# Sine product of the rotation split between VectorE and GpSimd, with separate issue orders for the first and last head group

### Which function is being tuned?

```python
xn = _layernorm(x, axis=-1)
q = xn @ dequant(q_codes, q_scales)      # 32 heads x 128
k = xn @ dequant(k_codes, k_scales)      # 8 heads x 128
v = xn @ dequant(v_codes, v_scales)
q, k = rope(q), rope(k)                  # re = xe*cos - xo*sin; ro = xo*cos + xe*sin
scores = einsum(q, k) * HD ** -0.5 + causal
out = softmax(scores) @ v
s = out @ dequant(o_codes, o_scales)
h = gelu(xn @ inter_w + inter_b)
g = silu(h @ output_w + output_b)
return x + s * g
```

### Which lines change?

GpSimd makes the sine product of the tiles K0, Q1, Q3, Q4 and Q6 of every group; VectorE keeps the other five. The one semaphore of the sine product becomes two, one for each engine, and `wait_sine` picks the right one. The call lists of all engines and of the DMA queue are rewritten: the first and the last groups have lists of their own, and the order inside the loop that is left for the middle groups is altered too. In the first group `scales_of_second_half` now stands ahead of the first `add_partial`, and `transpose_x` 4 to 7 stand earlier among the projections. In the last group the four `ffn2(7, 1, ...)` stand between `attend(7, 3, 0)` and `attend(7, 3, 1)`; before, three of them stood ahead of the first and the fourth between the two. No other arithmetic is changed.

```diff
+SINES_ON_POOL = ["K0", "Q1", "Q3", "Q4", "Q6"]
+SINES = [[t for t in TILES if t not in SINES_ON_POOL], SINES_ON_POOL]
...
-        sin_done, cos_done, rope_done = sem("sin_done"), sem("cos_done"), sem("rope_done")
+        cos_done, rope_done = sem("cos_done"), sem("rope_done")
+        sin_done = [sem("sin_done_vector"), sem("sin_done_pool")]
...
+        def wait_sine(engine, n):
+
+            if n >= 0:
+                g, name = n // len(TILES), TILES[n % len(TILES)]
+                by = 1 if name in SINES_ON_POOL else 0
+                engine.wait_ge(sin_done[by], len(SINES[by]) * g + SINES[by].index(name) + 1)
...
+            def rope_sin_product(g, name):
+                if not exists(g):
+                    return
+                n = tile(g, name)
+                pool.wait_ge(swap_landed[n % SLOTS], 32 * (n // SLOTS) + 32)
+                nc.gpsimd.tensor_tensor(rope_sin[:, n % SLOTS, :], rope_sin[:, n % SLOTS, :], sin_t, ALU.mult
+                                        ).then_inc(sin_done[1], 1)
...
-                pool.wait_ge(sin_done, n + 1)
+                wait_sine(pool, n)
...
+            for turn in range(2, 7):
+                rot_lo(turn - 1, "Q2")
+                rope_sin_product(turn - 1, "Q3")
+                rope_sum(turn - 1, "Q3")
+                scale_b(turn - 1, 3)
+                rot_lo(turn - 1, "Q3")
+                split_lo_b(turn - 1, 0)
+                rope_cos(turn - 1, "K1")
+                split_lo_b(turn - 1, 1)
+                split_lo_b(turn - 1, 2)
+                split_lo_b(turn - 1, 3)
+                rope_cos(turn - 1, "Q4")
+                rope_sum(turn - 1, "K1")
+                rope_sin_product(turn - 1, "Q4")
...
-                after(act, sin_done, n - SLOTS + 1)
+                wait_sine(act, n - SLOTS)
...
-                                        ).then_inc(sin_done, 1)
+                                        ).then_inc(sin_done[0], 1)
...
+            scales_of_second_half(0)
+
+
+            add_partial(0, "K0", 1)
+            add_partial(0, "K0", 2)
+            add_partial(0, "K0", 3)
+            split_lo_w1(-1, 0)
+            add_partial(0, "Q0", 1)
+            add_partial(0, "Q0", 2)
+            add_partial(0, "Q0", 3)
+            xT_lo(0, 4)
+            add_partial(0, "Q1", 1)
+            split_lo_w1(-1, 1)
+            add_partial(0, "Q1", 2)
+            add_partial(0, "Q1", 3)
+            split_lo_w1(-1, 2)
+            add_partial(0, "Q2", 1)
+            add_partial(0, "Q2", 2)
+            rope_sin_product(0, "Q0")
+            add_partial(0, "Q2", 3)
+            xT_lo(0, 5)
+            add_partial(0, "Q3", 1)
+            add_partial(0, "Q3", 2)
+            add_partial(0, "Q3", 3)
+            xT_lo(0, 6)
+            split_lo_w1(-1, 3)
+            xT_lo(0, 7)
+            mask_max(0, 0, 0)
+            mask_max(0, 0, 1)
+
...
-            for turn in range(10):
-                ffn1(turn - 1, 0, 0, 1)
+            project(0, "K0", 0)
+            project(0, "K0", 1)
+            project(0, "K0", 2)
+            transpose_x(0, 4)
+            project(0, "K0", 3)
+            project(0, "Q0", 0)
+            project(0, "Q0", 1)
+            project(0, "Q0", 2)
+            transpose_x(0, 5)
+            project(0, "Q0", 3)
+            project(0, "Q1", 0)
+            project(0, "Q1", 1)
+            project(0, "Q1", 2)
+            transpose_x(0, 6)
+            project(0, "Q1", 3)
+            project(0, "Q2", 0)
+            project(0, "Q2", 1)
+            project(0, "Q2", 2)
+            project(0, "Q2", 3)
+            project(0, "Q3", 0)
+            project(0, "Q3", 1)
+            project(0, "Q3", 2)
+            transpose_x(0, 7)
+            project(0, "Q3", 3)
+            project_v(0, 0)
+            scores(0, 0, 0)
+            scores(0, 0, 1)
+            project_v(0, 1)
+            ffn1(0, 0, 0, 0)
+            ffn1(0, 0, 0, 1)
+            ffn1(0, 0, 1, 0)
+            ffn1(0, 0, 1, 1)
+
+            project(0, "K1", 0)
...
+            project_o(7, 2, 0, 0)
+            project_o(7, 2, 0, 1)
+            project_o(7, 2, 1, 0)
+            project_o(7, 2, 1, 1)
+
+            attend(7, 3, 0)
+            ffn2(7, 1, 0, 0)
+            ffn2(7, 1, 0, 1)
+            ffn2(7, 1, 1, 0)
+            ffn2(7, 1, 1, 1)
+            attend(7, 3, 1)
+            project_o(7, 3, 0, 0)
+            project_o(7, 3, 0, 1)
+            project_o(7, 3, 1, 0)
+            project_o(7, 3, 1, 1)
...
```

More of the change, by code:

```diff
@@ L512, in _ @@
+            rope_cos(7, "Q7")
+            rope_sum(7, "Q7")
+            rot_lo(7, "Q6")
+            rot_lo(7, "Q7")
         @block.scalar
@@ new lines, in _ @@
+            rot_hi(2, "K0")
+            split_hi_w1(1, 1)
+            exps(1, 3, 2)
+            split_hi_w1(1, 2)
+            h_split_hi(1, 1, 1)
+            first_partial(2, "Q2")
+            rot_hi(2, "Q0")
+            split_hi_v(2)
+            first_partial(2, "Q3")
+            exps(1, 3, 3)
+            read_b(2, 3)
+            prob_hi(1, 3, 2)
+            rot_hi(2, "Q1")
+            prob_hi(1, 3, 3)
+            for turn in range(3, 6):
+                split_hi_w1(turn - 2, 3)
+                exps(turn - 1, 0, 0)
@@ new lines, in _ @@
+            scores(0, 1, 2)
+            project(0, "Q5", 0)
+            project(0, "Q5", 1)
+            project(0, "Q5", 2)
+            project_o(0, 0, 0, 0)
+            project(0, "Q5", 3)
+            scores(0, 1, 3)
+            project(0, "Q6", 0)
+            attend(0, 0, 1)
+            project(0, "Q6", 1)
+            project(0, "Q6", 2)
+            project(0, "Q6", 3)
+            project(0, "Q7", 0)
+            project_o(0, 0, 0, 1)
+            project(0, "Q7", 1)
+            project(0, "Q7", 2)
@@ new lines, in _ @@
+            scores(0, 2, 0)
+            project_o(0, 0, 1, 0)
+            project_o(0, 0, 1, 1)
+            project(0, "Q7", 3)
+            ffn1(0, 1, 0, 0)
+            scores(0, 2, 1)
+            ffn1(0, 1, 0, 1)
+            attend(0, 1, 0)
+            ffn1(0, 1, 1, 0)
+            ffn1(0, 1, 1, 1)
+            ffn2(0, 0, 0, 0)
+            ffn2(0, 0, 0, 1)
+            project(1, "K0", 0)
+            scores(0, 2, 2)
+            project(1, "K0", 1)
+            attend(0, 1, 1)
+            ffn2(0, 0, 1, 0)
@@ new lines, in _ @@
+            project(1, "K0", 2)
+            project(1, "K0", 3)
+            scores(0, 2, 3)
+            ffn2(0, 0, 1, 1)
+            project(1, "Q0", 0)
+            scores(0, 3, 0)
+            project(1, "Q0", 1)
+            scores(0, 3, 1)
+            project(1, "Q0", 2)
+            project_o(0, 1, 0, 0)
+            project_o(0, 1, 0, 1)
+            project(1, "Q0", 3)
+            project(1, "Q1", 0)
+            attend(0, 2, 0)
+            project_o(0, 1, 1, 0)
+            project(1, "Q1", 1)
@@ new lines, in _ @@
+            scores(1, 0, 0)
+            project(1, "Q3", 2)
+            ffn2(0, 1, 0, 0)
+            project(1, "Q3", 3)
+            project_v(1, 0)
+            scores(1, 0, 1)
+            project_v(1, 1)
+            attend(0, 3, 0)
+            ffn2(0, 1, 0, 1)
+            scores(1, 0, 2)
+            ffn1(1, 0, 0, 0)
+            ffn1(1, 0, 0, 1)
+            ffn2(0, 1, 1, 0)
+            ffn2(0, 1, 1, 1)
+            attend(0, 3, 1)
+            scores(1, 0, 3)
+            scores(1, 1, 0)
@@ new lines, in _ @@
+            project_o(0, 3, 0, 0)
+            ffn1(1, 0, 1, 0)
+            ffn1(1, 0, 1, 1)
+            scores(1, 1, 1)
+            project(1, "K1", 0)
+            project_o(0, 3, 0, 1)
+            project(1, "K1", 1)
+            scores(1, 1, 2)
+            project(1, "K1", 2)
+            project_o(0, 3, 1, 0)
+            project(1, "K1", 3)
+            project(1, "Q4", 0)
+            attend(1, 0, 0)
+            project(1, "Q4", 1)
+            project(1, "Q4", 2)
+            project_o(0, 3, 1, 1)
@@ new lines, in _ @@
+            project(1, "Q4", 3)
+            project(1, "Q5", 0)
+            attend(1, 0, 1)
+            project(1, "Q5", 1)
+            project_o(1, 0, 0, 0)
+            project(1, "Q5", 2)
+            project_o(1, 0, 0, 1)
+            project(1, "Q5", 3)
+            scores(1, 1, 3)
+            project(1, "Q6", 0)
+            project_o(1, 0, 1, 0)
+            project(1, "Q6", 1)
+            project_o(1, 0, 1, 1)
+            project(1, "Q6", 2)
+            project(1, "Q6", 3)
+            ffn2(1, 0, 0, 0)
@@ new lines, in _ @@
+            project(1, "Q7", 0)
+            ffn2(1, 0, 0, 1)
+            scores(1, 2, 0)
+            project(1, "Q7", 1)
+            project(1, "Q7", 2)
+            ffn2(1, 0, 1, 0)
+            project(1, "Q7", 3)
+            ffn1(1, 1, 0, 0)
+            scores(1, 2, 1)
+            ffn1(1, 1, 0, 1)
+            ffn1(1, 1, 1, 0)
+            ffn1(1, 1, 1, 1)
+            attend(1, 1, 0)
+            project(2, "K0", 0)
+            scores(1, 2, 2)
+            ffn2(1, 0, 1, 1)
+            project(2, "K0", 1)
```

(183 more changed lines are left out.)

1879 lines of the change are left out of this document (1539 added, 340 removed).

### What does the profiler show before the change?

The page is one execution under the profiler, slowest core; times in us unless marked ns, Lnnn a source line. Parts: engine busy times, 40 slices in busy tenths (PEclk is TensorE's granted clock), DMA queues, the critical chain, the costliest instruction groups (busy, mean ns, idle before and its releaser), DMA issues.

```text
span 719.8 us, 14582 instructions
## 1 busy us (share of the span) xinstructions
PE 668.1 (93%) x4512; PEld 385.7 (54%) x4512; DVE 634.6 (88%) x1518; ACT 504.7 (70%) x1308; POOL 418.0 (58%) x332
## 2 busy tenths in 40 slices
PE   2878999999999899999999999999999999999975
PEld 2263555746466464855456464665547455574632
DVE  5799989798999989788998998879999998879977
ACT  3578596767869497675867678685976858686761
POOL 2695737486375745767274773848368573748500
PEclk9999999999999999999999999999999999999999
DMA  9447634584356733656356842647345762328425
GB/s 328 158 119 197 166 63 94 121 208 100 89 141 161 198 77 80 154 143 144 73 131 157 205 92 64 148 110 195 79 111 143 202 148 60 86 40 210 69 44 140
DMA packets 139276, 94.38 MB, mean 131 GB/s; under 512 B 105920, under 2 KB 106176, under 8 KB 139200
## 3 DMA queue, kind: packets, MB, share of 16 engines
q1 hardware_dynamic: 139056, 93.38, 53.3%
q10 hardware_dynamic: 144, 0.07, 0.0%
HBM read 45.18 MB, written 2.10 MB: 66 GB/s over the span
## 4 chain that ended last, share of the span: by engine, by line
PE 47%; DVE 26%; issue 9%; ACT 8%; POOL 5%; DMA 3%; SPq 1%; POOLq 0%; ACTq 0%; DVEq 0%
DVE part L867 8%; PE ps_proj L1168 6%; PE ps_proj L1169 5%; PE ps_o L1263 5%; PE ps_o L1265 5%; PE ps_o L1264 5%; DVE rope_sin L875 4%; DVE prob L914 3%; PE ps_proj L1149 3%; PE ps_proj L1151 3%; PE ps_proj L1150 3%; POOL rot L439 3%; DVE w_lo L944 2%; ACT prob L634 2%; DMA rope_sin<-part 2%
## 5 line engine op out<-in xcount | busy, mean ns | idle before, releaser
L431 POOL TENSOR_TENSOR rot<-part,const 128x512 f32<-128x512 f32 x80 | 113.0, 1416 | 90.3 <-DVE part L867 90.3
L867 DVE SCALAR_TENSOR_TENSOR part<-ps_proj,q_scale,part 128x512 f32<-128x512 f32 x192 | 143.1, 746 | 13.4 <-PE ps_proj L1169 9.6
L439 POOL TENSOR_TENSOR rot<-rot,rope_sin 128x512 f32<-128x512 f32 x80 | 103.6, 1296 | 46.8 <-DVE rope_sin L875 46.8
L1168 PE MATMUL ps_proj<-xnT_hi,wq_code 128*128 128x512 f16 x256 | 98.2, 384 | 5.8 <-DVE part L867 4.8
L914 DVE SCALAR_TENSOR_TENSOR prob<-ps_s,rowinv,prob 128x128 f16<-128x128 f32 (+1 forms) x256 | 93.4, 410 | 11.0 <-ACT prob L634 10.2
L1263 PE MATMUL ps_o<-wb_hi,aT_hi 128*128 128x512 f16 x256 | 97.9, 382 | 3.3 <-DVE acc L937 1.7
L1169 PE MATMUL ps_proj<-xnT_lo,wq_code 128*128 128x512 f16 x256 | 97.7, 382 | 0.0
L1264 PE MATMUL ps_o<-wb_lo,aT_hi 128*128 128x512 f16 x256 | 97.6, 381 | 0.0
L1265 PE MATMUL ps_o<-wb_hi,aT_lo 128*128 128x512 f16 x256 | 97.5, 381 | 0.0
L607 ACT ACTIVATE qT_hi<-rot 128x512 f16<-128x512 f32 x64 | 40.5, 633 | 68.7 <-POOL rot L439 68.2
L451 POOL TENSOR_TENSOR qT_lo<-rot,qT_hi 128x512 f16<-128x512 f32 x64 | 78.9, 1236 | 14.1 <-ACT qT_hi L607 14.1
(11 more groups left out here) (112 smaller groups left out, 1822.8 us busy)
## 6 DMA issues: line engine op xcount, KB each, us to landing
code_ring<-codes SPq DMA_DIRECT2D x80, 256.0 KB, 3.4
rope_sin<-part SPq DMA_DIRECT2D x160, 128.0 KB, 2.3
scale_buf<-scales SPq DMA_DIRECT2D x40, 256.0 KB, 5.2
w_stage<-w SPq DMA_DIRECT2D x32, 256.0 KB, 3.0
yacc<-x SPq DMA_DIRECT2D x4, 512.0 KB, 5.5
pT<-prob SPq DMA_TRANSPOSE x64, 3.7
scale_buf<-x SPq DMA_DIRECT2D x1, 1024.0 KB, 5.7
b_stage<-x SPq DMA_DIRECT2D x1, 1024.0 KB, 6.1
```

The source lines that it names most:

```text
L431: nc.gpsimd.tensor_tensor(rot[:, n % SLOTS, :], part[:, n % SLOTS, :], cos_t, ALU.mult).then_inc(cos_done, 1)
L439: nc.gpsimd.tensor_tensor(rot[:, n % SLOTS, :], rot[:, n % SLOTS, :], rope_sin[:, n % SLOTS, :], ALU.add).then_inc(rope_done, 1)
L867: nc.vector.scalar_tensor_tensor(out=part[:, n % SLOTS, :], in0=ps_proj[k % 2][:, :], scalar=scale, in1=part[:, n % SLOTS, :], op0=ALU.mul ...
L1168: nc.tensor.matmul(ps_proj[k % 2][:, :], w, xnT_hi[:, k, tokens], start=True, stop=False)
```

### What were the times without the change?

| quantity | before |
|---|---|
| time, median of 3 (range) | 718.21 us (717.5 to 719.09) |
| profiled execution, its own time | 721.68 us |
| its span | 719.8 us |
| mean granted TensorE clock | 0.995 |
| TensorE (PE) busy | 668.1 us (93%) |
| VectorE (DVE) busy | 634.6 us (88%) |
| ScalarE (ACT) busy | 504.7 us (70%) |
| GpSimd (POOL) busy | 418.0 us (58%) |

### What happened to the run time?

The edit saved 1.6% of the run time.

The kernel took 706.73 us (median of 4, 706.49 to 707.98) against 718.65 us before (median of 4, 717.50 to 719.93). The ratio is 0.9837, 95% interval 0.9816 to 0.9858: 11.9 us faster. The profiled execution after took 706.49 us, like its median; the one before took 721.68 us, 3.0 us above its median.

The account below looks back on a forecast made before the run. TensorE was taken to bound the middle of the kernel, with VectorE close behind. Gains of 5 us (middle), 2 (start) and 3 (end) sum to 10 us, giving 708 us, in 699 to 718 with 8 chances in 10.

Parts of the forecast that it names:

- the middle: Seven middle windows: relieving VectorE of sine products recovers a third to a half of TensorE's 12 us visible idle, 5 us.
- the start: From 36 to 60 us, TensorE idle 6.0 us: two fewer sine products on VectorE and a reordered first group give perhaps 2 us.
- the end: Before the last attend: most of the second half's ffn2 work fills TensorE's wait on a 4.97 us probabilities transpose, 3 us.
- VectorE's saving: Across the groups: 40 sine products of 1051 ns leave VectorE, 42 us in all, about 5.3 us per group.
- GpSimd's own cost: Across the groups: each moved sine product takes about 1296 ns on GpSimd, adding 6.5 us per group.
- The named risk: Tile-to-scores path: in-order GpSimd's sine product adds latency, costing 13 us and giving 721 us; slower had chance 0.11.

### Why was the prediction right in its total and wrong in its terms?

The main cause is the order written for the first group, together with the split: 8.0 us of the gain are there when TensorE has done the first eighth of its work, and with only the order of the first one and a half groups put back to the old one the same stretch took 9.9 us longer. Next comes the order of the last group, up to 5.3 us. The kernel went from 718.65 to 706.73 us; 708 us was forecast, in 699 to 718. That the total came out so close is in part luck, as a term that was too large and one that was far too small made up for each other.

- **Direction and size were right.** The forecast gain of 10 us stands against 11.9 us measured. But its three terms were 5 us for the middle, 2 for the start and 3 for the end. By TensorE's progress through the same work (cut at 80, 160 and 560 of 641 us of its own work), the traces give 3.3, 8.0 and 4.2 us (some 3 us of these 15.5 belong to a profiled execution of before that was slower than its median).
- **The start was under-sized, 2 us against 8.** It was read from one window (36 to 60 us), in which TensorE had 6 us idle; that window itself gained 3.1 us. The gain begins earlier: with two transposes of x behind the first projections, these start at 15.60 instead of 19.39 us; and an idle stretch of 1.60 us, behind which TensorE ran at the 1.2 GHz level up to 33 us, is gone. Order and split need each other here. TensorE reaches 80 us of its work at 116.5 us in the old order without the split, 118.6 us with it, at 112.4 and 113.6 us in the new order without the split (two placements of the product), and at 108.5 to 108.8 us in all five kernels that have both. So the split costs 2 us in the old order and is worth 4 to 5 us in the new, as far as these placements tell: without it, VectorE stood 3.0 and 5.9 us for swaps in that stretch, and TensorE ran some 3 us at half rate (granted clock 0.50 at 31 to 33 and at 45 to 47 us), which costs up to 1.7 us.
- **The end came out near its size, but its reason was misread.** The forecast said that ffn2 fills a hole of 4.97 us, the last transpose of probabilities. Those 4.97 us are the transpose's length; TensorE worked through most of it before too and stood only 1.94 us ahead of the last attend, and 2.10 us ahead of an earlier one. After has neither wait. The whole order of the last group is worth up to 5.3 us by a run of its own (712.00 us with the old one, some 2 us of which can be the price of changing orders there). Moving the ffn2 calls into the hole, with a few calls beside them and the transposes at the start, gave 724.57 us: TensorE then stood 5.23 us ahead of the attend in front of the hole. In the new list the last scores are computed ahead of four output projections and the work is dealt out anew on all engines; which of these moves brings the gain isn't shown.
- **The step that failed is the middle: VectorE's relief does not carry the gain.** It was taken that 42 us less on VectorE would give back a third to half of TensorE's 12 us of idle time. The split alone in the old order made the kernel slower, 721.74 against 718.50 us. With the middle groups in the old order, taking the split out of groups 2 to 6 changed 721.65 to 719.90 us. From 160 to 560 us of its work TensorE needs 422.8 us before, 419.8 after, and 420.8 to 422.0 in the four kernels with the old order there, split or not. It is not that VectorE kept nobody waiting: of TensorE's 11.3 us of idle time in that stretch before, 8.8 ended with VectorE. But most of what the relief takes off there comes back as waits for GpSimd: with the split alone, the waits that ended with VectorE fell from 8.8 to 6.0 us, and those that ended with GpSimd rose from 0.3 to 2.9.
- **VectorE's saving was over-sized too.** It is 29 us less busy, not 42. The mean of 1051 ns did not hold for the products that were moved: in the trace of before they took 951 ns in the mean, 38 us in all, and the 40 that stayed 1150 ns. Those that stayed take 1220 ns now, 3 us more in all, and the low halves of the ffn's hidden tiles (`hT_lo`) take 33.4 us instead of 27.2. In both traces the product is short when GpSimd is idle beside it for over nine tenths of its time: 680 ns before (10 of 80) and 692 ns after (5 of 40); all others took 1104 and 1295 ns in the mean. The Trainium skill, "GPSIMD Engine Reference", section "1. Specifications", says that GpSimd's SBUF interfaces are shared with VectorE, with contention for instructions that have two SBUF inputs; the traces agree with that, by these means. GpSimd's own cost was right: 1327 ns against the 1296 ns taken.
- **The named risk was real.** GpSimd's product lengthens the path from tile to scores: TensorE's wait for the low half of q rose from 0.9 to 8.3 us with the split alone, and is 6.3 us in the kernel after. The 13 us named as its price did not come, as the whole loss of the split alone was 3.2 us.
- **What stays open.** With all products on VectorE the new order took 749 us, but VectorE then stood 38 to 43 us behind the swaps, which sat too close ahead of their products. So that number is at least in part the price of a badly placed product, and up to 11 to 14 us of it can be the clock (mean granted 0.985 and 0.981); what VectorE's relief is worth in the middle under the new order is not shown. Kernels with the new ends and the old order in the middle took 720 to 722 us, 13 to 15 us more than after, 10 us of it in the stretch in which the order changes, and 740 us with a gradual change; so these runs do not tell the worth of the middle's new order apart from the price of changing orders.

### What carries over to other kernels?

When every engine works from a fixed list, the busy share of the second engine does not price a relief of it: look for what TensorE stands for, and for what it will stand for once the work is moved. Moving one call, or one engine's calls, often only moves the wait (a few moves at the two ends made the kernel before 6 us slower), while lists rewritten together, with the split, gave 12 us. The length of a transfer on the chain that ended last is not TensorE's idle time: 4.97 us of transpose stood for 1.94 us of it here. To see where two orders differ, compare the time that the bottleneck engine needs for the same stretch of its own work. A product that depends on a DMA holds up everything behind it in its engine's list (38 to 43 us on VectorE under the new order), which speaks for the engine that can afford to stand still.

### What was not expected of the hardware?

- An idle stretch of only 1.60 us on TensorE, in a part of the kernel before with many small waits, was followed by matmuls at 0.43 us apiece for 3 us; one of 2.10 us near its end was too. With the last group's old order put back into the new kernel, TensorE stood 2.11 us at the same place, behind the same matmuls, and full rate followed; so it did behind 1.45 us at 32 us in the kernel after. So the cost of such a wait is not its length alone; what decides it isn't shown.
- The same product, 128x512 in f32 with both inputs in SBUF, took from 0.67 to 1.84 us on VectorE. Beside an idle GpSimd it took 680 to 692 ns in the mean, else 1104 to 1295 ns (before and after). A kernel's mean does not follow GpSimd's busy share alone: it was 1220 ns at 67% and 1137 ns at 66%. On GpSimd it took 1.26 us at least and 1.33 us in the mean.
